# Constant matmuls of the mean weights in TensorE's waits, in four kinds of stages of an eight-core kernel

### What does this kernel compute?

```python
x = x + _L0_attn_a_ref(_layernorm(x), ...)   # 16 heads, normed q and k
x = x + _L0_ffn_ref(_layernorm(x), ...)      # "local block": 6 layers, local attention + GELU
x = x + _L0_attn_b_ref(_layernorm(x), ...)   # latent attention, causal
x = x + _L0_ffn_ref(_layernorm(x), ...)      # local block again
x = x + _L1_attn_a_ref(_layernorm(x), ...)   # linear attention
x = x + _L1_ffn_ref(_layernorm(x), ...)      # SwiGLU feed-forward
x = x + _L1_attn_b_ref(_layernorm(x), ...)   # causal attention ("split")
x = x + _L1_ffn_ref(_layernorm(x), ...)      # SwiGLU feed-forward
...
# _L0_attn_b_ref
c_q = x @ W_dq
Q = (c_q @ W_uq).reshape(Bx, Sx, N_HEADS, D_K)
c_kv = x @ W_dkv
K = (c_kv @ W_uk).reshape(Bx, Sx, N_HEADS, D_K)
V = (c_kv @ W_uv).reshape(Bx, Sx, N_HEADS, D_K)
scores = jnp.einsum('bqhd,bkhd->bhqk', Q, K) / math.sqrt(D_K)
```

### What was edited?

A new helper issues n matmuls of `mean_w` with itself, the moving side repeated to 512 columns, float32, into a PSUM bank that nobody reads at that time. They wait for nothing of their own and nobody waits for them, but what follows in TensorE's program starts behind them. They stand: in the latent stage 3 before x is final, 3 behind the norm's variance, 1 behind the first projection, 25 behind the values; in the split stage 3, 1 and 22 at the like places; in the linear stage 3 behind the variance and 10 before the wait for the normed output; in each feed-forward 3 behind the variance. One wait is new: the latent stage waits until the local block's projections are read before it writes their bank.

```diff
--- before.py
+++ after.py
@@ -132,6 +132,11 @@
                 self.sems[n] = self.ctx.enter_context(self.nc.semaphore(n))
         got = [Events(self.sems[n], self.counted, n) for n in names]
         return got[0] if len(got) == 1 else got
+
+    def keep_clock(self, pe, bank, n):
+
+        for _ in range(n):
+            pe.matmul(self.ps[:, bank, :].rearrange("p (i c) -> p i c", c=P), self.mean_w[:, :], self.mean_w[:, None, :].to_broadcast([P, TB, P]), start=True, stop=True)
 
     def region(self, start, size):
 
@@ -938,8 +943,11 @@
     def all_done(eng):
         eng.wait_ge(z_ffn.sem, z_ffn.at(TILES))
 
+    def projections_read(eng):
+        eng.wait_ge(rope_done.sem, rope_done.at(STEPS))
+
     stage = Stage(sync, gpsimd, tensor, scalar, vector)
-    stage.all_done = all_done
+    stage.all_done, stage.projections_read = all_done, projections_read
     return stage
 
 
@@ -1004,6 +1012,7 @@
     else:
         Q_BANKS, K_BANKS, AV_BANK, MISC_BANK, ROW_BANK = (0, 1, 2), (3, 4, 7), 5, 6, 7
     LN_HALVES = norm_halves(ps, (2, 3, 4, 5))
+    WARM_BANK = 1
     LAG = 9
     RING = 8
     AV_AT = {1: (0,), 2: (1,), 3: (2, 3)}
@@ -1207,6 +1216,8 @@
 
             if (b := batch_at(k, -10)) is not None:
                 if add_z:
+                    local.projections_read(pe)
+                    core.keep_clock(pe, WARM_BANK, 3)
                     pe.wait_ge(x_summed.sem, x_summed.at(b + 1))
                 for cols, middle, _ in LN_HALVES:
                     pe.matmul(middle, core.centring[:, :], x[:, cols], start=True, stop=True).then_inc(mean_mm.sem, 1)
@@ -1214,12 +1225,15 @@
                 for h, (cols, _, var) in enumerate(LN_HALVES):
                     pe.wait_ge(squared.sem, squared.at(h + 1))
                     pe.matmul(var, core.mean_w[:, :], x1[:, 0, cols], start=True, stop=True).then_inc(var_mm.sem, 1)
+                if add_z:
+                    core.keep_clock(pe, WARM_BANK, 3)
             if kind == "latent":
                 if (b := batch_at(k, -7)) is not None:
                     pe.wait_ge(row_done.sem, row_done.at(2))
                     if b == 0:
                         pe.wait_ge(prep_dve.sem, prep_dve.at(2))
                     pe.matmul(ROW[0:64, :], w[:, 0, 0:64], hb[:, 0, :], start=True, stop=True).then_inc(latent_mm.sem, 1)
+                    core.keep_clock(pe, WARM_BANK, 1)
                 if (b := batch_at(k, -5)) is not None:
                     pe.wait_ge(latent_kept.sem, latent_kept.at(b + 1))
                     pe.matmul(ROW, w[0:32, 1, :], lat[:, b % 2, 0, :], start=True, stop=True).then_inc(q_mm.sem, 1)
@@ -1270,6 +1284,8 @@
                 else:
                     pe.wait_ge(k_kept.sem, k_kept.at(b + 1))
                 values(b)
+                if add_z:
+                    core.keep_clock(pe, WARM_BANK, 25)
 
         def scores(k, n_):
 
@@ -1679,6 +1695,7 @@
     WIDTH = 2 * QS + 2 * P
     Q_BANKS, K_BANKS, AV_BANK, MISC_BANK, ROW_BANK = (0, 1, 2), (3, 4, 7), 5, 6, 7
     ROW = ps[:, ROW_BANK, :]
+    WARM_BANK = 4
     LN_HALVES = norm_halves(ps, (0, 1, 2, 3))
     LAG, RING = 11, 8
     AV_AT = {1: (0,), 2: (1,), 3: (2, 3)}
@@ -1867,6 +1886,7 @@
                 for t in range(TB):
                     last = pe.matmul(ROW[:, t * P:t * P + P], hb[:, t * P:t * P + P], w[:, 2, :], start=True, stop=True)
                 last.then_inc(v_mm.sem, 1)
+                core.keep_clock(pe, WARM_BANK, 22)
             hs, ht = head_at(k, 0), head_at(k, LAG)
             for n_ in range(NP):
                 if hs is not None:
@@ -2106,6 +2126,7 @@
             if (b := batch_at(k, 13)) is not None:
                 if b == 0:
                     pe.wait_ge(ld_wp.sem, ld_wp.at(64))
+                core.keep_clock(pe, KV_BANK, 10)
                 pe.wait_ge(out_normed.sem, out_normed.at(NORMED * (b + 1)))
                 pe.matmul(ps[:, KV_BANK, :], wp[:, :], on, start=True, stop=True).then_inc(y_mm.sem, 1)
             if (b := batch_at(k, -4)) is not None:
@@ -2116,6 +2137,7 @@
                 for h, (cols_, _, var) in enumerate(LN_HALVES):
                     pe.wait_ge(norm_act.sem, norm_act.at(h + 1))
                     pe.matmul(var, core.mean_w[:, :], rs[:, cols_], start=True, stop=True).then_inc(norm_mm.sem, 1)
+                core.keep_clock(pe, KV_BANK, 3)
             if (b := batch_at(k, 0)) is not None:
                 if b == 0:
                     pe.wait_ge(ld_w.sem, ld_w.at(96))
@@ -2320,6 +2342,7 @@
                 for h, (cols, _, var) in enumerate(LN_HALVES):
                     pe.wait_ge(norm_act.sem, norm_act.at(h + 1))
                     pe.matmul(var, core.mean_w[:, :], se[:, 1, cols], start=True, stop=True).then_inc(norm_mm.sem, 1)
+                core.keep_clock(pe, 2, 3)
             if k == 2:
                 pe.wait_ge(norm_dve.sem, norm_dve.at(2))
                 for j in range(T):
```

### Where does the old version spend its time?

One profiled execution on the slowest core, in us unless ns is written; L12 is line 12 of the kernel. 1 busy time (PEld: TensorE's weight loads), 2 busy tenths in 40 slices (PEclk: granted clock), 3 DMA queues, 4 the chain that ended last, 5 costly groups with the idle time before them and its releaser, 6 DMA issues.

```text
span 1205.8 us, 34986 instructions; the slowest of 8 cores (1190.0 to 1205.8 us)
## 1 busy us (share of the span) xinstructions
PE 1053.8 (87%) x14384; PEld 612.9 (51%) x14384; DVE 856.3 (71%) x1470; ACT 860.3 (71%) x2210; POOL 607.4 (50%) x504
## 2 busy tenths in 40 slices
PE   5779789999999899995497899999999999867767
PEld 3612246556666566663142356666665666543334
DVE  1584378988888798873283788888888889735352
ACT  2428369998999799994254689999998998944424
POOL 3011177767677766751030777776766776520010
PEclk9979799999999999997597999999999999968778
DMA  7462202020111100000304020201102100010020
GB/s 215 139 235 88 87 3 72 3 89 2 55 38 45 54 19 3 3 2 1 104 4 174 2 72 2 69 23 55 37 20 73 29 4 2 3 38 1 13 68 5
DMA packets 28599, 58.80 MB, mean 49 GB/s; under 512 B 4548, under 2 KB 20914, under 8 KB 23880
## 3 DMA queue, kind: packets, MB, share of 16 engines
q1 hardware_dynamic: 27576, 50.27, 13.0%
q10 hardware_dynamic: 864, 6.29, 1.4%
HBM read 47.84 MB, written 8.59 MB: 47 GB/s over the span
## 4 chain that ended last, share of the span: by engine, by line
PE 49%; DVE 9%; ACT 5%; issue 2%; DMA 1%; SPq 1%; DVEq 0%; ACTq 0%; POOL 0%
PE ps L479 9%; PE ps L524 8%; PE ps L513 5%; PE ps L540 5%; PE ps L485 2%; PE ps L580 2%; PE ps L574 2%; PE ps L567 2%; PE ps L494 2%; PE ps L558 1%; PE ps L554 1%; DVE nm L1556 1%; DVE ssq L820 1%; DVE rb L814 1%; PE ps L1352 1%
## 5 line engine op out<-in xcount | busy, mean ns | idle before, releaser
L410 POOL TENSOR_TENSOR ra<-ra,rb 128x1024 f32<-128x1024 f32 x96 | 226.8, 2362 | 105.4 <-DVE rb L814 103.1
L524 PE MATMUL ps<-wvo,z 128*32 128x512 f32 x1536 | 214.1, 604 | 4.4 <-ACT vs L656 2.9
L479 PE MATMUL ps<-wq,z 128*128 128x512 f32 x384 | 185.7, 607 | 9.3 <-DVE rb L814 5.2
L421 POOL TENSOR_TENSOR qkr<-ra,inv 128x1024 f32<-128x1024 f32 x96 | 182.9, 1905 | 15.9 <-DVE pt L835 2.5
L677 ACT ACTIVATE pr<-ps,neg 128x64 f32<-128x64 f32 x768 | 167.9, 347 | 4.0 <-DVE neg L789 3.9
L806 DVE TENSOR_TENSOR ra<-ps,rope 128x1024 f32<-128x1024 f32 x96 | 117.0, 1218 | 72.4 <-ACT sq L648 72.4
L656 ACT ACTIVATE vs<-ps 128x512 f32<-128x512 f32 x192 | 113.0, 589 | 56.9 <-PE ps L524 56.5
L814 DVE TENSOR_TENSOR rb<-ps,rope 128x1024 f32<-128x1024 f32 x96 | 116.3, 1212 | 0.0
L820 DVE TENSOR_REDUCE ssq<-sq 128x16 f32<-128x1024 f32 x96 | 116.0, 1208 | 0.0
L513 PEld LDWEIGHTS ps<-kt,qt 64*32 64x32 f32 x6144 | 90.0, 107 | 47.1 <-ACT ps L684 31.3
L648 ACT ACTIVATE sq<-ps 128x1024 f32<-128x1024 f32 x96 | 98.1, 1021 | 21.5 <-PE ps L479 21.3
(11 more groups left out here) (294 smaller groups left out, 1987.0 us busy)
## 6 DMA issues: line engine op xcount, KB each, us to landing
wvo<-wvo_scratch SPq DMA_DIRECT2D x12, 1024.0 KB, 5.8
wq<-in_L_ffn_Wqkv SPq DMA_DIRECT2D x12, 1024.0 KB, 6.2
wvo_scratch<-pt ACTq DMA_DIRECT2D x6, 1024.0 KB, 12.2
w<-in_L_ffn_W SPq DMA_DIRECT2D x12, 341.0 KB
pt<-in_L_ffn_Wqkv SPq DMA_DIRECT2D x6, 512.0 KB, 8.4
pt<-in_L_ffn_Wo SPq DMA_DIRECT2D x6, 512.0 KB, 9.3
w<-in_L_ffn_W SPq DMA_DIRECT2D x12, 128.0 KB
ks<-norm_pieces SPq DMA_DIRECT2D x6, 192.0 KB
```

Of the source, the lines that this page charges most:

```text
L410: pool.tensor_tensor(ra[:, m % 2, :, :], ra[:, m % 2, :, :], rb[:, :, :], ALU.add).then_inc(sum_done.sem, 1)
L421: pool.tensor_tensor(qkr[:, m % 2, :, :].rearrange("p s (h c) -> p (s h) c", c=HD), ra[:, m % 2, :, :].rearrange("p s (h c) -> p (s h) c", ...
L479: pe.matmul(PJ[:, qk, :], z[:, tile_cols(n)], wq[l % 2][:, at:at + 512], start=True, stop=True).then_inc(pj_ready.sem, 1)
L524: last = pe.matmul(VP[32 * j:32 * j + 32, :], z[:, w * WIN:w * WIN + WIN], wvo[l % 2][:, j, :], start=True, stop=True)
```

### How long did it take before?

| what | value |
|---|---|
| time, median of 3 runs | 1205.66 us (1204.53 to 1208.99) |
| time of the profiled execution | 1207.64 us |
| its span, slowest core (core 5) | 1205.8 us; the cores lie between 1190.0 and 1205.8 |
| mean granted TensorE clock, core 5 | 0.933 |
| busy share PE, DVE, ACT, POOL | 87%, 71%, 71%, 50% |
| local blocks | about 146 to 564 us and 649 to 1076 us |
| latent stage; linear and the stages behind it | about 564 to 649 us; 1076 us to the end |
| PE's waits, 1060 us to the end | `sx` of the two feed-forward norms 2.8 us together, `hb` of the linear norm 1.6 us, `hb` of the split norm 1.8 us |

### What was expected?

Single dependency chains through TensorE, ScalarE or VectorE and DRAM bound the kernel where the change acts, with TensorE at half clock. Stage terms of about +1, zero, +3 and +1 us were summed to about +4; forecast 1209 us, range 1200 to 1216.

### Did it help?

Run time went up by 0.83%.

The changed kernel took 1216.49 us (median of 7 runs, 1213.03 to 1220.86) against 1206.0 us for the kernel before beside it: ratio 1.0083, 95% interval 1.0063 to 1.0103. Times and ratios leave out the runs in the chip's slower state, in which the cores of a die ran at a lower granted clock. The profiled execution is that of core 4, its slowest.

What follows compares the result with a forecast made beforehand.

Steps and rivals of the forecast that it cites:

- the latent stage: Latent stage: values start at 576.4, fills end near 598.7, behind the 597.27 of before; with VectorE's maxima starting late, about +1 us.
- the split stage: Split stage: 22 fills, 18.9 us in a wait of 13.30; chain gains 0.6, first heads get 1 us back; about +3.
- the linear stage: Linear stage: 10 fills, 8.6 us in a wait of 5.24, cost +3.2; faster matmuls and centring return about 3.4; around zero.
- the likeliest case: Whole kernel: time within 0.5% of the kernel before, chance 0.6.
- The mechanism: Where the fills stand: the gain in clock is real, but the long fills outlast their waits; sum about +4 us.
- the price of a fill: All fills: about 0.86 us each at full clock when they follow each other, read from three 128x512 float32 matmuls in 2.74 us.
- The three fills in front of the sum of x: Latent stage: three fills, 2.6 us, are longer than the norm's wait, which costs 0.4 us.
- The chain of projections: Latent stage: three projections and the centring, brought to full clock, are worth about 3.9 us.
- The 25 fills: Latent stage, behind the values: 25 fills take 21.5 us, where TensorE's wait is 15.25 us.
- the last feed-forward: Last feed-forward, half as wide: three 512-column fills in a gap of 1.7 us, about +1 us.
- The other side: Whole kernel: no fill outlasts its wait, gains of 3.9, 3.4 and 2 us remain, about 1197 us; faster by over 0.5%: 0.13.

### Why was the prediction right in its mechanism and too small in its size?

The forecast was 1209 us (1200 to 1216), slower by 3 us; the kernel took 1216.49 us against 1206.0, and the likeliest case, a change within 0.5%, did not come. The stages were forecast at +1, 0, +3 and +1 us, which makes +5 where the sum says +4 and the forecast has +3. The mechanism, fills that outlast the waits they stand in, is what the runs show; the step that failed is the latent stage, +1 us forecast and +5.4 measured.

**The main cause.** TensorE runs its program in order, and the fills in front of the first score matmuls are longer than the wait that they fill. Behind the values of the latent stage stand 25 fills, 23.1 to 23.8 us on the eight cores, in a wait for the loads of 14 to 18 us (before); in the split stage 22 fills, 19.05 us, in a wait of 12.1 to 16.3. The first latent score moved from 34.3 to 40.1 us behind the last matmul group of the block before, its down projection, and the first split score from 23.6 to 28.5 us behind the centring. With these fills taken out and all others kept the ratio to the kernel before is 1.0009 instead of 1.0083; with them alone it is 1.0132; with 15 and 14 of them, which end before the loads, it is 0.9984.

**Right: the price of a fill.** It was read from its like as 0.86 us at full clock; 22 took 19.05 us with the tail of the last, ten 8.75. (Three gate matmuls that took 4.35 us were read as the clock rising in the last of them; it rose at 1125.0 us, in the second. Nothing in the sum hangs on it.)

**Right: the split stage.** Fills of 18.9 us in a wait of 13.3 were to end 4 us late; the median is 4.9. That about 1 us of it comes back behind the first score held too (34.4 to 33.6 us), and so did its reason, the first heads at full clock: with the long fills shortened, the four cores that kept the full clock took 33.6 to 33.8 us, or 34.2 with a wait of 0.56 us for a load, and the four whose clock fell at the first heads 34.1 to 34.6.

**Right: the linear stage comes out near zero.** The ten fills end 3 us after the normed output is there, and the faster projections and feed-forward give about as much back: the two stretches together went from 52.3 to 52.8 us. (The figure is good to a microsecond or so: before, four cores took 50.7 us and four 54.1 to 54.3, and in two further runs with the same fills there the medians add up to 54.0 and 53.4.)

**Wrong: the size of the latent stage, +1 us forecast, +5.8 - 0.4 = +5.4 measured.** Three terms were sized for a full clock that was not there, or for a half clock that most cores did not have:

- The three fills in front of the sum of x were to cost 2.6 us at full clock. On five of eight cores they began at half clock and took 3.7 to 4.9 us. The wait there was too short for that: the centring on those cores came 5.0 to 6.2 us behind the down projection, where 3.2 to 3.9 had been usual. On the other three they took 2.74, and the centring came after 3.35.
- The chain of projections was to gain 3.9 us with its centring. From the centring to the values the median went from 13.1 to 10.7 us, a gain of 2.3. The price was read on the slowest core, where the first projection took 1.97 us at half clock; on six of the eight cores it had taken 1.07 before the change too. The clock also fell again in the chain on six cores: on core 4 the key projection took 1.71 us for 1.12 at full clock, and on all six the values took 2.07, the half-clock time. That is up to 0.6 us ahead of the values and 0.9 in them. The likely reason is that the projections out of the latent vectors use 32 rows of the array: with the long fills put on 32 rows as well, TensorE stood at half clock although it was busy all the time, and the 25 fills took 42.9 us on core 0. By both items the values began at a median 15.8 us behind the down projection, for 17.0 before: 1.2 us gained instead of 3.5.
- The 25 fills were to take 21.5 us. They met half clock on every core and took about 2 us more. Busy time in single microseconds of the changed kernel's core 4, the granted clock third from the end:

```profile
575.00:576.00 1.00, 0.41 (x1) 0.00 (x0) 0.00 (x0) 0.55 (x1) 0.00 (x0) 1.00 0.00 0
576.00:577.00 1.00, 0.90 (x2) 0.29 (x2) 0.00 (x0) 0.05 (x1) 0.00 (x0) 0.75 0.00 0
577.00:578.00 1.00, 0.81 (x1) 0.00 (x0) 0.00 (x0) 0.15 (x1) 0.00 (x0) 0.50 0.00 0
...
582.00:583.00 1.00, 1.00 (x2) 0.34 (x1) 0.00 (x0) 0.82 (x2) 0.00 (x0) 0.50 0.66 226
583.00:584.00 1.00, 1.00 (x3) 0.44 (x2) 0.00 (x0) 0.00 (x0) 0.00 (x0) 0.84 0.73 251
```

The clock fell at about 576.5 us, in the course of the 32-row projections, and rose at about 583.3 only, with the second of the 128-row fills. The "TensorE: Matmul & The Clock Gate" page of the Trainium skill (What's actually happening) has the default state throttled, with activity releasing it, and only two levels of the gate. On the two levels the rows agree, with 0.50 and 1.00 and the values between them in the microsecond of a step.

**Wrong: about +1 us for the last feed-forward.** The stretch from its centring to the last instruction of PE has a median of 10.3 us in both profiled executions (8.2 to 11.4 before, 10.3 to 10.7 with the change). The fills, 4.1 us at half clock on core 4, cost there about what full clock gave the matmuls behind them.

**The other side.** The way to a faster kernel was that none of the fills outlasts its wait, at 1197 us. With the long fills shortened to that, the time was 1203.48 us at a ratio of 0.9984, a gain of about 2 us and not 9. The ten fills of the linear stage still outlast their wait there (its two stretches took 53.4 us for 52.3), and the first latent score came 2.3 us earlier than before, where the chain was to bring 3.9; with all the small fills and none of the long ones the ratio was 1.0009.

### What carries over to other kernels?

Filler work on an in-order engine is free only as long as it ends before what the engine waits for; count it as duration of a fill times number against the shortest wait that any core shows, and size the fill at half clock if the clock can be down where it begins. What is then gained is the speed of the chain behind the wait, and only as far as no other engine sets its pace: full clock at the first heads gave the score stages 0.4 and 0.6 us. Here the best variant stood at a ratio of 0.9984 (0.9964 to 1.0004), and ten and eight fills more in two places took it to 1.0083. A filler must also be wide in rows: 25 on 32 rows ran at half clock throughout and took 42.9 us for 23.4. The same may hold for the chain it is meant to speed up.

### What did the runs show of the hardware?

- A TensorE that is busy without a gap can still be at half clock. With the 25 and 22 fills on 32 rows of the array the granted clock was 0.50 for nearly the whole of the latent ones (42.9 us for 25, where 128 rows took 23.4), and it fell from 1.00 in the course of the split ones (32.0 to 34.4 us for 22, where 128 rows took 19.05). In the changed kernel it fell around the latent chain, of 32-row matmuls, on all cores, and in the split chain, of 128-row ones with one gap of 0.7 us fewer, on none. Only 32 and 128 rows were tried, and the local blocks have narrow matmuls at full clock too (their score matmuls use 64 rows), so where the border lies is open.
- The eight cores ran the 22 fills at the same stage of the program, each in 19.05 us, 0.86 us for one, and the granted clock was 0.50 or 1.00, nothing else, in all of the six profiled executions. The same page of the Trainium skill (Seeing it yourself) expects 13/16 of the clock once three cores of a die run dense matmuls. By that figure, as an estimate, the fills would take 19.05 x 16/13 = 23.4 us; none of these rows shows it, and for this stretch the measurement decides. The fills' operands are one constant throughout, where the page speaks of random data, so it is no test of the page for those.
- With 12.2 to 15.2 us of matmuls beside them the loads landed as early as with none, to 0.4 us: the first score came 17.6 and 16.0 us behind the key projection, against 17.9 and 15.6.
